# A fused image-text transformer layer: position rows added by VectorE, one gate product per block, norms on GpSimd, and a prologue and a last back half of their own

## The edit

- Token tiles: the position row and `btok` are no longer added by a product with the one-hot matrix `where`. `posx` (the 36 patch rows repeated) and `btok` on all partitions are loaded, GpSimd adds the two, and VectorE adds the sum while it takes the token product from PSUM (ScalarE took it before).
- Gate: the gate's high and low parts stand side by side in 16 columns before they are transposed, so each `mix` block is one product with K=16 in place of two with K=8. `wT` and `mix` stand elsewhere among the other jobs of slot 6, and two of the four high and low parts of `s` are made in slot 6.
- Norms: GpSimd normalises the rows of front and back. Before, ScalarE took two of the three tiles of the back and the token tiles, and VectorE the third and the text.
- Prologue: the slots 0 to 4 of body -1 are replaced by a sequence of their own on each engine. The first two weight splits' low parts go to GpSimd, the relative bias is stored and loaded in two halves, and the third token tile is made in slot 7 of body -1.
- Last back half: body 8 is replaced by `tail`, a sequence of its own on each engine, with filler transposes while the norm is computed, the norm on VectorE and ScalarE, `down` by blocks into three banks of their own, and a store per tile of 92 rows.

```diff
-    tok = [("tok", t, 0) for t in ([0, 1] if b < 0 else [b + 2]) if t < XTILES]
+    tok = [("tok", b + 2, 0)] if 1 <= b < XTILES - 2 else []
+    early_tok = [("tok", 2, 0)] if b < 0 else []
+    xf = [("xf", f, 0), ("xf", f, 1)] if f > 0 else []
     first, second = {
         0: (qk + [("wob", k, 0)], [("wob", k, 1)] + v),
         1: (qk + [("aback", k, 0), ("aback", k, 1)], tok + v),
         2: (qk, v + [("xb", k, 0), ("xb", k, 1)]),
         3: (qk + [("logit", k, 0), ("u", k, 0), ("v", k, 0)], [("u", k, 1), ("v", k, 1)] + v),
         4: (qk + [("u", k, 2), ("v", k, 2)], [("u", k, 3), ("v", k, 3)] + v),
-        5: (v + [("xf", f, 0), ("xf", f, 1), ("woa", a, 0)] + qk, [("woa", a, 1)]),
-        6: (qk + [("wT", k, 0)], v + [("mix", k, i) for i in range(FT)]),
-        7: (qk, v + [("down", k, 0), ("down", k, 1)]),
+        5: (v + xf + [("woa", a, 0)] + qk, [("woa", a, 1)]),
+        6: (qk[:1] + [("wT", k, 0)] + qk[1:] + [("mix", k, 0)],
+            [("mix", k, 1)] + v[:1] + [("mix", k, 2)] + v[1:] + [("mix", k, 3)]),
+        7: (qk + early_tok, v + [("down", k, 0), ("down", k, 1)]),
...
-BODIES = range(-1, GROUPS + 1)
-ORDER = [j for b in BODIES for n in range(SLOTS) for part in slot_jobs(b, n) for j in part]
-SIDED = ("xf", "xb", "logit", "wT")
+LAST = GROUPS - 1
+BODIES = range(-1, GROUPS)
+TAIL = [(kind, LAST, i) for kind, i in (
+    ("wob", 0), ("wob", 1), ("aback", 0), ("aback", 1), ("xb", 0), ("xb", 1), ("u", 0), ("logit", 0), ("v", 0), ("u", 1),
+    ("v", 1), ("u", 2), ("v", 2), ("u", 3), ("v", 3), ("wT", 0), ("mix", 0), ("mix", 1), ("mix", 2), ("mix", 3))]
+START = [("tok", 0, 0), ("tok", 1, 0), ("xf", 0, 0), ("xf", 0, 1)]
+FIRST_SLOT = 5
+SLOTS_OF = {b: range(FIRST_SLOT if b < 0 else 0, SLOTS) for b in BODIES}
+ORDER = START + [j for b in BODIES for n in SLOTS_OF[b] for part in slot_jobs(b, n) for j in part] + TAIL
+SIDED = ("xf", "xb", "logit")
...
-                    side, r = int(g == 1), P * g % NPATCH
                     for kt in range(KT):
-                        pe.matmul(ps[:, 0:D], xt[side][:, kt, :], Wtok[:, kt, :], start=(kt == 0), stop=False)
-                    mm = pe.matmul(ps[:, 0:D], where[:].rearrange("p a b -> p (a b)")[:, r:r + P], posb[:, :],
-                                   start=False, stop=True)
+                        mm = pe.matmul(ps[:, 0:D], xt[int(g == 1)][:, kt, :], Wtok[:, kt, :], start=(kt == 0),
+                                       stop=(kt == KT - 1))
                 elif kind == "xf":
-                    pe.wait_ge(ln_out["front"], 2 * g + 2)
...
-                    pe.matmul(ps[:, 0:COLS], select[:, i, :], wT[0][:, :], start=True, stop=False)
-                    mm = pe.matmul(ps[:, 0:COLS], select[:, i, :], wT[1][:, :], start=False, stop=True)
+                    mm = pe.matmul(ps[:, 0:COLS], select[:, i, :], wT[:, :], start=True, stop=True)
...
+            def tail(g):
+                dense("wob", g, 0)
+                dense("wob", g, 1)
+                for k in range(KD):
+                    job = Job("aback", g, k)
+                    pe.wait_ge(taken[job.bank], job.before)
+                    wait_taken(Job("wob", g, k))
+                    for t in range(TILES):
+                        mm = pe.transpose(psD[0:RT, job.bank, P * t:P * t + P], aT[:, k, RT * t:RT * t + RT], ident[:, :])
+                    mm.then_inc(dense_done, 1)
+                keep_clock(30, psT[:, 1, :])
+                jobs = [Job("xb", g, i) for i in range(KD)]
+                for job in jobs:
+                    pe.wait_ge(taken[job.bank], job.before)
+                for t in range(TILES):
+                    if t < 2:
+                        pe.wait_ge(tail_rows_dve, t + 1)
+                    else:
+                        pe.wait_ge(tail_rows_act, 1)
+                    for i, job in enumerate(jobs):
+                        mm = pe.transpose(psD[:, job.bank, RT * t:RT * t + RT], xn[:, t, P * i:P * i + P], ident[0:RT, 0:RT])
+                        if t == TILES - 1:
+                            mm.then_inc(dense_done, 1)
+                job = Job("u", g, 0)
+                pe.wait_ge(taken[job.bank], job.before)
+                for k in range(KD):
+                    wait_taken(jobs[k])
+                    mm = three(psD[:, job.bank, 0:COLS], [w[:, 0, 0, k, :] for w in Wup], [x[:, k, :] for x in XB],
+                               k == 0, k == KD - 1)
+                mm.then_inc(dense_done, 1)
+                for j in TAIL[TAIL.index(("logit", g, 0)):]:
+                    dense(*j)
+                for f in range(FT):
+                    low = (s_lo, g * FT + f // 2 + 1) if f % 2 == 0 else (tail_lo, f // 2 + 1)
+                    pe.wait_ge(s_hi, g * FT + f + 1)
+                    if f < FT - 1:
+                        for t in range(TILES):
+                            rows = slice(RT * t, RT * t + RT)
+                            pe.matmul(tail_bank[t][0:RT, 0:D], sT[0][:, f, rows], Wdown[0][:, f, :], start=(f == 0), stop=False)
+                            pe.matmul(tail_bank[t][0:RT, 0:D], sT[0][:, f, rows], Wdown[1][:, f, :], start=False, stop=False)
+                        pe.wait_ge(*low)
+                        for t in range(TILES):
+                            rows = slice(RT * t, RT * t + RT)
+                            pe.matmul(tail_bank[t][0:RT, 0:D], sT[1][:, f, rows], Wdown[0][:, f, :], start=False, stop=False)
+                        continue
+                    for t in range(TILES):
+                        rows = slice(RT * t, RT * t + RT)
+                        pe.matmul(tail_bank[t][0:RT, 0:D], sT[0][:, f, rows], Wdown[0][:, f, :], start=False, stop=False)
+                        pe.matmul(tail_bank[t][0:RT, 0:D], sT[0][:, f, rows], Wdown[1][:, f, :], start=False, stop=False)
+                        if t == 0:
+                            pe.wait_ge(*low)
+                        pe.matmul(tail_bank[t][0:RT, 0:D], sT[1][:, f, rows], Wdown[0][:, f, :], start=False, stop=True)                          .then_inc(tail_down, 1)
...
-            keep_clock(20)
+            keep_clock(16, psS[:, 1, :])
             pe.wait_ge(ones_ready, 1)
             pe.wait_ge(affine_consts, 32)
             pe.matmul(psT[:, 0, :], ones[:], affine_row[:].rearrange("o a e -> o (a e)"), start=True, stop=True)\
               .then_inc(affine_done, 1)
+            dense("tok", 0, 0)
             pe.wait_ge(table_consts, 16 * 2)
             pe.matmul(psC[0:HEADS, 0, 0:NREL], table_sb, onehot_sb, start=True, stop=True).then_inc(rel_done, 1)
-            pe.wait_ge(masks_made, 3)
+            dense("tok", 1, 0)
+            pe.wait_ge(clsn_ready, 1)
+            for k in range(KD):
+                mm = pe.transpose(psS[:, 0, BATCH * k:BATCH * k + BATCH], clsn32[:, P * k:P * k + P], ident[0:BATCH, 0:BATCH])
+            mm.then_inc(clsT_done, 1)
+            keep_clock(40, psS[:, 1, :])
+            dense("xf", 0, 0)
+            dense("xf", 0, 1)
+            pe.wait_ge(masks_made, 4)
...
-            def normalise_back(g):
-                act.wait_ge(ln_shift["back"], g + 1)
-                w = ln["back"]
-                for t in range(2):
-                    last = act.activation(xn[:, t, :], h_res[g % 2][:, t, :], ACT.Identity,
-                                          bias=w["nm"][0:RT, t:t + 1], scale=w["rs"][0:RT, t:t + 1])
-                last.then_inc(ln_out["back"], 1)
-
-            def normalise_front(g, tiles):
-                act.wait_ge(ln_shift["front"], g + 1)
-                w = ln["front"]
-                for t in tiles:
-                    last = act.activation(xn_tok[t % 2][:], tokx[t % 2][:], ACT.Identity,
-                                          bias=w["nm"][:, t % 2:t % 2 + 1], scale=w["rs"][:, t % 2:t % 2 + 1])
-                last.then_inc(ln_out["front"], 1)
+                    act.copy(wT[:, :], ps[0:2 * E, 0:COLS]).then_inc(taken[job.bank], 1)
+
+            def high_part(g, t):
+                job = Job("mix", g, t)
+                act.wait_ge(taken[job.bank], job.before + 1)
+                act.copy(sT[0][:, t, :], act_f[:, t, :]).then_inc(s_hi, 1)
...
+                if kind == "tok":
+                    dve.wait_ge(pos_ready, g + 1)
+                    if g >= 2:
+                        dve.wait_ge(tok_stored[g % 2], 16 * RUNS_UPTO[g - 2])
+                        dve.wait_ge(ln_out["front"], g - 1)
+                    dve.tensor_tensor(tokx[g % 2][:], ps[:, 0:D], pos_of[g], ALU.add).then_inc(free, 1)
...
+            def top2_low_part(g):
+                dve.wait_ge(gate_rounded, g + 1)
+                lo_part(gate_parts[:, :, E:2 * E], gate_parts[:, :, 0:E], gate_hi_part[:]).then_inc(gate_ready, 1)
...
+            def normalise_back(g):
+                w = ln["back"]
+                pool.wait_ge(ln_rstd["back"], g + 1)
+                for t in range(TILES):
+                    last = pool.tensor_scalar(xn[:, t, :], h_res[g % 2][:, t, :], w["mv"][0:RT, t, 0:1],
```

(124 more changed lines are left out.)

305 lines of the change are left out of this document (183 added, 122 removed).

## The computation

```python
patches = _patchify(x, 16)                           # 32 images, 36 patches of 768 values each
tok = einsum('bnd,de->bne', patches, W) + b
h = concatenate([cls, tok], axis=1) + pos_embedding  # 37 rows of 256 per image
h = layernorm(h) * gamma + beta
h = concatenate([h, txt], axis=1)                    # 69 rows per image
h = h + attention(layernorm(h), Wq, Wk, Wv, Wo, bias_of(rel_bias_table))   # 16 heads of 64
x2 = layernorm(h)
logits = x2 @ gate_w                                 # 8 experts
topv, topi = top_k(logits, 2); w = softmax(topv)
s = silu(x2 @ Wu) * (x2 @ Wv)                        # 64 values for each expert
h = h + sum over the two chosen experts of w * (s @ Wo)
```

## The kernel as it stood

| what | value |
| --- | --- |
| time, median of 3 runs | 586.56 us (584.38 to 589.16) |
| the profiled execution | 585.26 us, span 583.4 us |
| mean granted clock of TensorE | 0.952 |
| busy: TensorE, VectorE, ScalarE, GpSimd | 541.2, 329.3, 292.3, 215.8 us (93, 56, 50, 37% of the span) |
| GpSimd's two passes over a pair's probabilities | 1.11 us and 1.13 us, 64 times each |
| GpSimd's gating product, 276 columns | 0.80 us, 32 times |
| successive products of 276 columns, start to start | 0.13 us at full clock, 0.23 us at half clock |
| first product of attention's weights | at 29.44 us |
| last product of body 7 | ends at about 541.5 us |
| last back half: first `xb` transpose; first `down` product; last VectorE sum | at 552.76; 570.78; 577.46 us |

### Its profile

The page is one execution under the profiler, slowest core; times in us unless marked ns, Lnnn a source line. Parts: engine busy times, 40 slices in busy tenths (PEclk is TensorE's granted clock), DMA queues, the critical chain, the costliest instruction groups (busy, mean ns, idle before and its releaser), DMA issues.

```text
span 583.4 us, 13884 instructions
## 1 busy us (share of the span) xinstructions
PE 541.2 (93%) x5540; PEld 499.8 (86%) x5540; DVE 329.3 (56%) x798; ACT 292.3 (50%) x689; POOL 215.8 (37%) x233
## 2 busy tenths in 40 slices
PE   6778899999999999999999999999999999899575
PEld 4567788889998999899999999899999999898574
DVE  2555866684556653675456653675547645655331
ACT  1346565566535653565436653555446653564121
POOL 2133433344524543343423542344434442434022
PEclk8989999999999999999899989999999989898877
DMA  7452212000011001100011001100010001000000
GB/s 222 78 171 76 82 46 83 29 11 11 1 50 38 11 1 29 49 11 10 1 51 37 11 1 34 44 11 11 8 43 10 2 2 40 1 1 2 21 0 21
DMA packets 13817, 19.86 MB, mean 34 GB/s; under 512 B 2274, under 2 KB 10137, under 8 KB 13721
## 3 DMA queue, kind: packets, MB, share of 16 engines
q1 hardware_dynamic: 13219, 18.44, 10.9%
q10 hardware_dynamic: 534, 0.53, 0.3%
HBM read 14.89 MB, written 5.13 MB: 34 GB/s over the span
## 4 chain that ended last, share of the span: by engine, by line
PE 77%; ACT 8%; DVE 7%; issue 4%; POOL 2%; DMA 1%; ACTq 0%; DVEq 0%
PE psD L371 15%; PE psD L372 12%; PE psD L373 12%; PE psC L505 6%; PE psS L483 6%; PE psD L391 5%; PE psT L493 4%; PE psD L416 3%; PE psD L469 2%; PE psD L470 2%; PE psD L471 2%; ACT prob L615 2%; POOL prob L991 1%; ACT V L576 1%; DVE mx L887 1%
## 5 line engine op out<-in xcount | busy, mean ns | idle before, releaser
L371 PE MATMUL psD<-XT_hi,Wqkv_hi 128*128 128x276 f32 x384 | 126.9, 330 | 2.0 <-DVE XT_lo L684 2.0
L1008 POOL TENSOR_TENSOR prob<-prob,rc 69x552 f32<-69x552 f32 x64 | 72.3, 1130 | 152.3 <-DVE rc L919 152.3
L991 POOL TENSOR_TENSOR prob<-prob,mx 69x552 f32<-69x552 f32 x64 | 70.8, 1107 | 141.5 <-DVE mx L887 141.5
L372 PE MATMUL psD<-XT_lo,Wqkv_hi 128*128 128x276 f32 x384 | 114.8, 299 | 0.0
L373 PE MATMUL psD<-XT_hi,Wqkv_lo 128*128 128x276 f32 x384 | 114.2, 297 | 0.0
L371 PEld LDWEIGHTS psD<-XT_hi,Wqkv_hi 128*128 128x128 f32 x384 | 75.6, 197 | 8.4 <-issue 1.6
L882 DVE TENSOR_TENSOR prob<-psS,bias 69x552 f32<-69x552 f32 x64 | 46.4, 726 | 53.3 <-PE psS L483 53.3
L373 PEld LDWEIGHTS psD<-XT_hi,Wqkv_lo 128*128 128x128 f32 x384 | 76.1, 198 | 0.0
L372 PEld LDWEIGHTS psD<-XT_lo,Wqkv_hi 128*128 128x128 f32 x384 | 76.1, 198 | 0.0
L917 DVE TENSOR_REDUCE sm<-prob 69x8 f32<-69x552 f32 x64 | 46.0, 719 | 47.2 <-ACT prob L615 47.2
L643 ACT CAST ctxT_hi<-psC 128x276 fp32r<-128x276 f32 x64 | 24.9, 389 | 68.4 <-PE psC L505 68.4
(11 more groups left out here) (162 smaller groups left out, 1207.3 us busy)
## 6 DMA issues: line engine op xcount, KB each, us to landing
xt<-xp SPq DMA_DIRECT2D x9, 384.0 KB, 3.1
stage<-wqkv SPq DMA_DIRECT2D x6, 384.0 KB, 4.4
out<-act_f SPq DMA_DIRECT2D x8, 276.0 KB
h_res<-h SPq DMA_DIRECT2D x4, 276.0 KB
xt<-h SPq DMA_DIRECT2D x4, 276.0 KB
text<-txt SPq DMA_DIRECT2D x8, 128.0 KB, 2.5
h<-txt SPq DMA_DIRECT2D x8, 128.0 KB
act_f<-wqkv SPq DMA_DIRECT2D x2, 384.0 KB, 6.5
```

What stands on the lines that cost most here:

```text
L371: pe.matmul(out_ap, w[0], x[0], start=first, stop=False)
L372: pe.matmul(out_ap, w[0], x[1], start=False, stop=False)
L991: pool.tensor_tensor(pr[:], pr[:], mx[m % 2][:].unsqueeze(2).to_broadcast((S, 2 * GB, S)), ALU.subtract).then_inc(shifted, 1)
L1008: pool.tensor_tensor(pr[:], pr[:], rc[m % 2][:].unsqueeze(2).to_broadcast((S, 2 * GB, S)), ALU.mult).then_inc(probs_ready, 1)
```

## Expected

TensorE was taken to bound the bodies. Gains of 7 (products), 3 (norms), 2 (prologue) and 6 (last back half) summed to 18 us, taken as 17: 569.5 us, with 560 to 580 us holding it 8 times in 10.

## Timing with the edit

Change in run time: +6.8%.

The changed kernel takes 626.24 us (median of 4 runs, 623.92 to 628.97) against 585.79 us before (median of 4): ratio 1.0683, 95% interval 1.0618 to 1.0749. It is 40 us slower where 17 us faster was forecast.

A forecast was written before the change was run, and what follows sets the result against it.

The forecast's parts named there:

- The norms on GpSimd: Full bodies: with norms on GpSimd, 37% busy, 3 of the 5.1 us of `xb` transposes' waits on ScalarE's V copies are saved.
- this rival, at 592 us: Full bodies: GpSimd's added norms make 15 slots late by 1.5 us, adding 22 us; slower by over 1% got 0.04.
- every slower outcome: Whole kernel: slower by over 1% than the kernel before, given a chance of 0.04.
- The clock: Last back half: clock 0.58 around TensorE's 5.0 us wait for normalised rows, later 0.74; no separate gain booked.
- The products taken off TensorE: Position products and mix products removed, 4 us each; seven eighths lies in full bodies, so 7 us gained.
- the position products: Nine token tiles: one-hot position product removed, two records, about 0.45 us a tile at full clock, 4 us.
- the mix blocks: 32 mixing blocks: one of two 276-column products removed from each, 0.13 us apart at full clock, 4 us.
- The last back half: After body 7's products: filler transposes, norm on two engines, `down` block by block, store per tile return 6 of 42 us.
- The prologue: Start: token products no longer wait for table or position rows, but GpSimd takes two weight splits before the norm's power; 2 us.

## Looking back

### Why the prediction was wrong

**The main cause.** The change made engines late that TensorE waits for, in three places of each full body, and TensorE's granted clock fell with the waits, from a mean of 0.952 to 0.913. Two of the three are large. With the old order of slot 6 put back alone the changed kernel went from 626.2 to 598.4 us; with the norms put back on ScalarE and VectorE alone it went to 600.8 us; with both, to 580.5 us; with VectorE's front statistics behind the slot's evictions as well, to 572.0 us, against 586 to 589 us for the kernel before. So 46 us of the 54 (49 by the ratios to the kernel before) are the order of slot 6 and the norms on GpSimd, in about equal parts, and 5 to 8 us are the place of the statistics.

**The norms on GpSimd: wrong, and the sign of the step.** I booked 3 us of gain, of the 5.1 us that the `xb` transposes waited for ScalarE's V copies, since ScalarE would be freed and GpSimd was busy only 37% of the time. That wait doubled instead, to 10.3 us (from 90 to 520 us), with the old order of slot 6 as with the new. The share says nothing: what counts is whether GpSimd is free when the next pair's maximum is ready. It spent 3.84 us on three tiles (two of 1.22 us and one of 1.44, with 0.87 us for the power ahead of them), and began the next pair's subtraction 2.6 us late; ScalarE's exp, the V copy queued behind it and a PSUM bank followed, and TensorE waited 1.7 us. Added to the kernel before, the norms and the statistics' new place made it slower by 13 us (ratio 1.0225); in the changed kernel the norms cost 18 us when they were the last thing undone and 25 to 28 us when the first.

I did name this rival, at 592 us, and gave every slower outcome 4%. I priced two or three tiles at 1.5 to 2.2 us from GpSimd's 0.80 us for a two-input product over 276 columns. A norm over 256 columns, with one input and two values per row, takes 1.22 us: the price of one operation is not that of another on this engine. The Trainium skill ("GPSIMD Engine Reference", section "Engine selection") has one-input elementwise work on GpSimd at roughly line rate; this trace does not agree: the same norm of 92 rows took VectorE 0.40 us in the last back half, when GpSimd was idle.

**The order of slot 6: not in the sum at all.** I counted the product that each mix block lost and didn't follow the banks. A job's place among the dense jobs fixes which take must be done three jobs later. In the old order the mix blocks came last, when VectorE had the softmax sum behind it. In the new one the vT product needs a bank that VectorE frees only after the sum, and the sum waits for exp: 1.4 us of standstill in each of six bodies. With the new order alone put into a kernel at 580.5 us it took 603.5 us (ratios to the kernel before 0.9852 and 1.0268).

**The statistics: overlooked.** Moving 1.2 us of VectorE work ahead of a `u` take looks like nothing on an engine that is busy 56% of the time. The bank it holds made TensorE wait 0.87 us in six bodies. Taking the move back made each of the six 1.05 us shorter at this place, 6.3 us, and the kernel 5 to 8.5 us faster (580.5 to 572.0 us on two chips, 5 us by the ratios).

**The clock: no term in the sum.** I named the clock for the last back half (0.58 and 0.74) and put its change in the bodies at nothing, without a reason. The mean granted clock fell from 0.952 to 0.913, from 28 us lost to 55 us, over half of the whole difference. Behind the new waits products run at the lower of the two levels, 1.2 GHz: 0.23 us apart in place of 0.13. The Trainium skill ("TensorE: Matmul & The Clock Gate", section "A second HAM failure mode: psum-queue depth-cycling") describes small idles between groups of products that cycle through PSUM banks, with a clock that swings between two levels and a throughput that suffers from the swings. The trace agrees: the granted clock was 0.67 in the stretch behind the wait of slot 6, and 0.78 to 0.91 in the one with the late norms. That the new order lowers the clock is shown by putting it in alone: the mean fell from 0.961 to 0.926. Whether the wait does it, or the other sequence of products that comes with it, no run separates.

**The products taken off TensorE: right in size, not in its terms.** I booked 7 us for the bodies, half for the position products and half for the mix blocks. With the three moves undone a full body takes 62.95 or 64.48 us where it took 63.75 or 65.28: 0.8 us each, 4 us over bodies 2 to 6, and 1.5 us more since one body fewer has the slow clock behind slot 6 (323.4 against 317.8 us). Nearly all of it is the position product: the distance from slot 1 to 2 fell from 8.90 to 8.13 us. Its two records stood 0.63 us long in TensorE's sequence, not the 0.45 I had. The mix blocks should have given 4 x 0.13 us a body and gave 0.13 us from slot 6 to 7: TensorE now waits for their banks, 1.4 and 1.0 us over six bodies, and the list of the kernel before has no such waits. That the two terms add up so near to the 7 us is partly luck.

**The last back half: right.** I booked 6 us; from the last pair's probabilities to the end it takes 46.5 us in place of 52.0 us, 5.6 us less, and 44.2 to 44.9 us in the five runs that undo one or more of the three moves. The share of each of its four parts wasn't tried.

**The prologue: wrong by some 3 us.** I booked 2 us. The token products did end 6.1 us earlier, but the norms' transposes start at 27.25 us against 27.20, and the first pair's probabilities are ready 0.9 us later (39.26 against 38.33 us). Over all traces that point lies at 38.8 to 40.3 us with the new prologue (six) and at 36.7 and 38.3 us with the old one (two). GpSimd took 1.8 us for each of two weight splits, and VectorE's beta steps beside them 2.04 and 1.89 us in place of 0.48. The Trainium skill ("GPSIMD Engine Reference", section "Key points") says that GpSimd shares its memory interfaces with VectorE and contends with VectorE's instructions that have two inputs there; the beta step has two, and the trace agrees. The power for the front norm took 1.50 us in place of 0.86. That this stretching is what ate the gain was read from the trace, not tried.

**What stays open.** Why the clock also falls behind slot 6 in some bodies without any long wait (6.5 us from slot 6 to 7 in some bodies and 8.0 in others of the same run, also with all three moves undone) is not settled, and with it why norms and statistics together cost 13 us in the kernel before, while in the changed kernel the norms alone cost 18 to 28.

### What to carry to other kernels

When engines run fixed sequences side by side, the price of a new instruction is what stands behind it in its own engine's order at that moment, and not its engine's busy share: follow the next three things that wait for it, down to the PSUM bank. A change of job order over a small ring of banks is a change of cost: write down for each job which take frees its bank and what stands ahead of that take. And undo the parts of a large change one by one: here some 14 us of real gain (ratio 0.9767) lay under 54 us of loss from three moves that had nothing to do with it.

### What the runs showed of the hardware

- A norm over 92 rows of 256 columns took 1.22 us on GpSimd, 0.60 us on ScalarE, and on VectorE 0.99 us beside a running GpSimd pass but 0.40 us with GpSimd idle.
- VectorE's step with two inputs over 128 rows of 256 columns took 2.04 and 1.89 us while GpSimd split a weight tile, ending 0.3 us after the split each time, and 0.48 us otherwise.
- A wait of 1.4 us on TensorE was followed by 10.4 us at a mean granted clock of 0.67 in each of five bodies. The order that brings it cost 23 us in all, and the wait itself is 8.2 us of that over six bodies.
- The same waits cost different amounts in different bodies, since the half-clock stretches moved: bodies 2 to 6 of one run, equal in work, took from 65.3 to 68.6 us.
